# A 3125-node graph network on one core: additions taken off GpSimd, folds moved into a far branch, and a gather-fed product issued twice with one wait per tile

## The diff under test

1. In the typed messages each tile of a slot gets a semaphore of its own, and TensorE waits for one tile's gather ahead of that tile's product rather than for all four at once. From the second block of 28 groups on, each product is issued twice: first into columns 256 to 511 of the same bank, which nothing reads, then as before.
2. The folds leave both closings and are done in the far branch after its passes; so is the first shift of the relative targets. The value that decides on the branch is read ahead of the near pass.
3. GpSimd's additions of the normalized rows to X at the start of the first expert stage are gone. In the first closing VectorE computes a scale `rise` = rstd + 1, ScalarE rescales X in place with it for four of the five groups of tiles (20 activations), and VectorE adds the last group itself.
4. In the expert stage ScalarE's wait on `marked` comes later, and VectorE splits the first expert's weights ahead of the router's choice.

```diff
@@ -716,6 +728,10 @@
         def near_sums(j):
             return c.ps[4 + j % 2][0:WIN, 0:D]
 
+        def unread(j):
+
+            return c.ps[4 + j % 2][0:WIN, D:2 * D]
+
         def window(s, j):
...
@@ -774,7 +790,7 @@
                     for q in range(SUP):
                         pool.indirect_dma_start(G[:, j % n, q, :], None, c.table1,
                                                 bass.IndirectOffsetOnAxis(idx[:, j, q:q + 1], 0)).then_inc(
-                            s[f"G_in{j % n}"], 16)
+                            s[f"G_in{j % n}{q}"], 16)
 
         def pe_near(pe):
             n = NEAR_SLOTS
@@ -783,9 +799,11 @@
                 k, j, sup = a
                 _, onehot, _ = window(sems[0], j)
                 pe.wait_ge(sems[0]["hot_ready"], sup + 1)
-                pe.wait_ge(sems[0][f"G_in{j % n}"], (k * (SUPS // n) + j // n + 1) * 16 * SUP)
                 pe.wait_ge(kept, sup + 1)
                 for q in range(SUP):
+                    pe.wait_ge(sems[0][f"G_in{j % n}{q}"], (k * (SUPS // n) + j // n + 1) * 16)
+                    if not (isinstance(k, int) and k == 0):
+                        pe.matmul(unread(j), onehot[:, q, :], G[:, j % n, q, :], start=False, stop=False, skip_group_check=True)
                     last = pe.matmul(near_sums(j), onehot[:, q, :], G[:, j % n, q, :], start=q == 0, stop=q == SUP - 1)
                     if q == SUP - 1:
                         last.then_inc(sems[0]["sup_done"], 1)
...
@@ -928,14 +947,18 @@
                     attention.on_vector(dve, name, g, h, windows_added)
             (loop_beside(step, -lead, opening, aside) if s is sems[0] else loop(step, -lead))(dve)
 
-        def both(eng, one):
-
+        def both(eng, one, opening=None, ending=None):
+
+            more = eng.value_load(far_i[0:1, 0:1], min_val=0, max_val=1)
             one(eng, sems[0], 0)
-            more = eng.value_load(far_i[0:1, 0:1], min_val=0, max_val=1)
             with eng.If(more > 0):
                 eng.wait_ge(first_done, 1)
+                if opening:
+                    opening(eng)
                 with eng.Fori(0, PASSES - 1) as p:
                     one(eng, sems[1], p)
+                if ending:
+                    ending(eng)
 
         with nc.Block() as block:
             @block.sync
@@ -958,11 +981,19 @@
                     dve.wait_ge(s["added"], (p + 1) * NSUP + ACCS)
                     if s is sems[0]:
                         dve.sem_inc(first_done, 1)
-
-                    dve.tensor_scalar(rel[:, :], rel[:, :], -float(WIN if s is sems[0] else FAR_WIN), None,
-                                      ALU.add).then_inc(s["shifted"], 1)
+                    else:
+                        shift(dve, s, FAR_WIN, p)
+
+                def shift(dve, s, by, p):
+                    dve.tensor_scalar(rel[:, :], rel[:, :], -float(by), None, ALU.add).then_inc(s["shifted"], 1)
                     dve.wait_ge(s["shifted"], p + 1)
-                both(dve, one)
+
+                def fold(dve):
+                    for b in range(KB):
+                        here = c.agg[:, b, 0:NODES]
+                        dve.tensor_tensor(here, here, c.agg[:, b, WRAP:WRAP + NODES], ALU.add).then_inc(folded, 1)
+                    dve.wait_ge(folded, KB)
+                both(dve, one, lambda dve: shift(dve, sems[0], WIN, 0), fold)
 
             @block.scalar
             def _(act):
...
@@ -1718,10 +1750,6 @@
 
             @block.vector
             def _(dve):
-                def fold(g):
-                    cols = c.agg[:, :, g * GC:(g + 1) * GC]
-                    dve.tensor_tensor(cols, cols, c.agg[:, :, WRAP + g * GC:WRAP + (g + 1) * GC], ALU.add).then_inc(s["folded"], 1)
-
                 def add_sums(g):
                     for t in tiles(g):
                         dve.wait_ge(s["summed"], t + 1)
...
@@ -1767,27 +1794,26 @@
                     dve.wait_ge(s["const_made"], 2)
                     dve.memset(one_row[0:1, :], 1.0).then_inc(s["const_made"], 1)
                     dve.tensor_tensor(const[0:1, :], gb[0:1, 1, :], c.mix_c[0:1, :], ALU.add).then_inc(s["const_made"], 1)
-                fold(1)
                 add_sums(0)
                 if first:
-                    fold(2)
                     inner.factors(dve, 0)
                     for g in range(NG):
                         if g + 1 < NG:
                             add_sums(g + 1)
                         close(g)
-                        if g + 3 < NG:
-                            fold(g + 3)
                         if g + 1 < NG:
                             inner.factors(dve, g + 1)
                         outer.factors(dve, g)
+                        if g + 1 < NG:
+                            group = slice(g * GROUP, (g + 1) * GROUP)
+                            dve.tensor_scalar(rise[:, group], outer.rstd[:, group], 1.0, None, ALU.add).then_inc(s["risen"], 1)
                         if g > 1:
                             take(g - 2)
                     take(NG - 2)
+                    dve.wait_ge(s["rows"], NT)
+                    dve.tensor_tensor(grouped(c.X, NG - 1), grouped(c.X, NG - 1), grouped(c.C, NG - 1), ALU.add)
                 else:
                     for g in range(NG):
-                        if g + 2 < NG:
-                            fold(g + 2)
                         outer.factors(dve, g)
                         if g + 1 < NG:
                             add_sums(g + 1)
@@ -1813,6 +1839,12 @@
                     act.wait_ge(s["turned"], t + 1)
                     act.activation(c.CT[:, :, t * TP:(t + 1) * TP], turned_bank(t).rearrange("p (b n) -> p b n", b=KB),
                                    ACT.Copy).then_inc(s["kept"], 1)
+
+                def lift(g):
+
+                    act.wait_ge(s["risen"], g + 1)
+                    for t in tiles(g):
+                        act.activation(c.X[:, t, :], c.X[:, t, :], ACT.Identity, scale=rise[:, t:t + 1], bias=outer.shift[:, t:t + 1])
 
                 eps = c.eps[0:TP, :]
                 if first:
@@ -1825,6 +1857,8 @@
                         if g + 1 < NG:
                             scale_inner(g + 1)
                         rows(g)
+                        if g + 1 < NG:
+                            lift(g)
                 else:
                     outer.root(act, 0, eps)
                     for g in range(NG):
...
@@ -1983,13 +2016,6 @@
                 sp.wait_ge(rows_made, ROW_STEPS)
                 sp.dma_start(c.gint[:, 0, :], at_node[:, :]).then_inc(rows_stored, 16)
                 sp.wait_ge(rows_stored, 16)
-
-            @block.gpsimd
-            def _(pool):
-                pool.wait_ge(s["ct_low"], NG)
-                for g in range(NG):
-                    tiles = slice(g * GROUP, (g + 1) * GROUP)
-                    pool.tensor_tensor(c.X[:, tiles, :], c.X[:, tiles, :], c.C[:, tiles, :], ALU.add).then_inc(s["x_added"], 1)
 
             @block.tensor
             def _(pe):
@@ -2104,11 +2130,11 @@
                 act.wait_ge(s["shifted"], 1)
                 act.activation(L, L, ACT.Exp).then_inc(s["exped"], 1)
                 act.activation(ct_part(ct_hi, 1), ct_part(c.CT, 1), ACT.Copy).then_inc(s["ct_high"], 1)
-                act.wait_ge(s["marked"], 1)
                 act.wait_ge(s["b1_in"], 16)
                 weights(0, 0)
                 for g in range(2, NG):
                     act.activation(ct_part(ct_hi, g), ct_part(c.CT, g), ACT.Copy).then_inc(s["ct_high"], 1)
+                act.wait_ge(s["marked"], 1)
                 body(0, n_body == 1)
                 with act.Fori(1, n_body - 1) as b:
                     body(b, False)
@@ -2145,8 +2171,6 @@
                     dve.wait_ge(s["y_psum"], i + 1 + 2 * GROUP)
                     if q == 0:
                         dve.wait_ge(s["y_added"], i + 1)
-                        if isinstance(b, int) and b == 0 and v < NG:
-                            dve.wait_ge(s["x_added"], g + 1)
                     c.fence(dve)
                     dve.scalar_tensor_tensor(out=c.X[:, t, :], in0=c.ps[3 + q][0:TP, 0:D],
                                              scalar=c.gate[:, t, bass.ds(b * 2 + j, 1)], in1=c.X[:, t, :], op0=ALU.mult,
@@ -2193,8 +2217,8 @@
                 do(dve.reciprocal(inv[:, :], total[:, :]))
                 do(dve.tensor_tensor(L, L, bc(inv[:, :], 2, n_exp), ALU.mult))
                 ct_low(1)
+                weights(0, 0)
                 router.choose(dve, do, L, 2.0, (0,))
-                weights(0, 0)
                 ct_low(2)
                 router.choose(dve, do, L, 2.0, (1,))
                 ct_low(3)
```

More of the change, by code:

```diff
@@ L301, in stage_edges @@
         msg = sb("msg", [128, 2, D])
-        first_done, marked = c.sem(tag + "first_done"), c.sem(tag + "marked")
+        first_done, marked, folded = c.sem(tag + "first_done"), c.sem(tag + "marked"), c.sem(tag + "folded")
```

(14 more changed lines are left out.)

## What the kernel has to compute

```python
xn = _layernorm(x)
x = x + _L0_gnn_ref(xn, edge_index, edge_attr_64, ...) + _L0_mix_ref(xn[None], ...)[0]
x = x + _L0_ffn_ref(_layernorm(x)[None], ...)[0]      # out = tokens + sum of gated experts
xn = _layernorm(x)
x = x + _L1_gnn_ref(xn, L1_gnn_weight, edge_weight1, src, dst, edge_type_16) + _L1_mix_ref(xn[None], ...)[0]
x = x + _L1_ffn_ref(_layernorm(x)[None], ...)[0]

def _L1_gnn_ref(h, weight, norm, src, dst, rel_type):   # the typed messages
    transformed = jnp.einsum('ni,rio->rno', h, weight)
    msg = transformed[rel_type, src] * norm
    return jax.ops.segment_sum(msg, dst, num_segments=h.shape[0])
```

## The kernel as it stood

| | before |
|---|---|
| time, median of 3 (lowest to highest) | 4456.41 us (4449.63 to 4461.38) |
| profiled execution: time, span | 4448.47 us, 4446.7 us |
| busy: PE, PE weight loads, DVE | 3746.6 us (84%), 3097.2 us (70%), 2971.7 us (67%) |
| busy: ACT, POOL | 2097.1 us (47%), 2152.0 us (48%) |
| mean granted TensorE clock | 0.907 |
| DMA | 509.55 MB, mean 115 GB/s |
| products of the typed messages (L789), first to last start | 2372.3 to 3513.7 us |

### One profiled run, no edit

The page is one execution under the profiler, slowest core; times in us unless marked ns, Lnnn a source line. Parts: engine busy times, 40 slices in busy tenths (PEclk is TensorE's granted clock), DMA queues, the critical chain, the costliest instruction groups (busy, mean ns, idle before and its releaser), DMA issues. The chain is left out here.

```text
span 4446.7 us, 86094 instructions
## 1 busy us (share of the span) xinstructions
PE 3746.6 (84%) x22567; PEld 3097.2 (70%) x22567; DVE 2971.7 (67%) x6856; ACT 2097.1 (47%) x4956; POOL 2152.0 (48%) x2102
## 2 busy tenths in 40 slices
PE   7899999999999987998996865556555679999996
PEld 6798988989898986997883432323332468888885
DVE  7698988989898978555332333223222369999998
ACT  3465655656565644775222100000000258888884
POOL 0355555555555531000004666666666357777772
PEclk9899999999999997999997987777777679999998
DMA  4465555556565630003553333333323123332225
GB/s 139 133 176 170 174 174 170 176 168 177 173 177 168 177 106 20 19 16 103 181 184 122 90 90 90 91 90 92 90 88 92 50 75 73 73 77 66 72 50 130
DMA packets 224283, 509.55 MB, mean 115 GB/s; under 512 B 48712, under 2 KB 91331, under 8 KB 217714
## 3 DMA queue, kind: packets, MB, share of 16 engines
q0 software_dynamic: 116736, 313.66, 24.6%
q1 hardware_dynamic: 103677, 187.83, 14.5%
q10 hardware_dynamic: 3679, 5.79, 0.4%
HBM read 434.34 MB, written 72.75 MB: 114 GB/s over the span
## 5 line engine op out<-in xcount | busy, mean ns | idle before, releaser
L775 POOL DMA_INDIRECT big<-table,e_idx x784 | 751.6, 959 | 978.4 <-DVE e_idx L866 589.7
L357 POOL DMA_INDIRECT big<-table,e_idx x784 | 765.9, 977 | 853.9 <-issue 286.8
L2340 POOL DMA_INDIRECT g_S<-gsrc,g_idx x512 | 616.4, 1204 | 190.4 <-issue 162.3
L436 ACT ACTIVATE e_hT_hi<-psum 128x256 fp32r<-128x256 f32 x784 | 300.2, 383 | 590.8 <-PE psum L376 505.7
L469 DVE TENSOR_TENSOR big<-psum,big 128x512 f32<-128x512 f32 x784 | 539.4, 688 | 47.3 <-PE psum L369 17.8
L896 DVE TENSOR_TENSOR big<-big,psum 128x128 f32 x196 | 56.6, 289 | 754.9 <-PE psum L802 347.7
L825 ACT ACTIVATE e_sums_kept<-psum 64x256 f32<-64x256 f32 x196 | 70.3, 375 | 1040.4 <-DMA gint<-big 445.8
L387 PE MATMUL psum<-e_w_hi,e_hT_hi 128*128 128x256 f32 x1568 | 509.5, 325 | 0.1
L789 PE MATMUL psum<-big,e_near_hot 128*64 128x256 f32 x1568 | 493.6, 463 | 14.8 <-DMA big<-table,e_idx 14.8
L387 PE MATMUL psum<-e_w_hi,e_hT_lo 128*128 128x256 f32 x1568 | 443.7, 283 | 0.0
L802 PE MATMUL psum<-ident,e_sums_kept 64*128 64x64 f32 x392 | 73.5, 276 | 438.9 <-ACT e_sums_kept L825 317.0
(11 more groups left out here) (428 smaller groups left out, 9444.0 us busy)
## 6 DMA issues: line engine op xcount, KB each, us to landing
big<-in_attr_t SPq DMA_DIRECT2D x392, 128.0 KB
g_rest<-gpart SPq DMA_DIRECT2D x128, 256.0 KB
big<-table,e_idx POOLq DMA_INDIRECT x1568
table<-C SPq DMA_DIRECT2D x26, 896.0 KB
table<-n_rows SPq DMA_DIRECT2D x24, 896.0 KB
experts<-g_region SPq DMA_DIRECT2D x15, 560.0 KB
g_S<-gsrc,g_idx POOLq DMA_INDIRECT x512
table<-big SPq DMA_DIRECT2D x25, 224.0 KB
```

The source lines that it names most:

```text
L357: pool.indirect_dma_start(G[:, j % 2, q, :], None, table, bass.IndirectOffsetOnAxis(idx[:, j, q:q + 1], 0)).then_inc(s[f"G_in{j % 2}{q}"], 16)
L775: pool.indirect_dma_start(G[:, j % n, q, :], None, c.table1, bass.IndirectOffsetOnAxis(idx[:, j, q:q + 1], 0)).then_inc(s[f"G_in{j % n}"], 16)
L2340: pool.indirect_dma_start(S[:, j, q, :], None, c.gsrc, bass.IndirectOffsetOnAxis(idx[:, j, 0, q:q + 1], 0)).then_inc(w_in[j], 16)
```

## On the chip

The kernel needs nearly the same time, 0.36% more.

| | before | after |
|---|---|---|
| time, median of 14 (lowest to highest) | 4451.77 us (4445.3 to 4461.38) | 4467.14 us (4455.03 to 4482.82) |
| ratio, 95% interval | | 1.0036 (1.0022 to 1.0049) |
| profiled execution: span, mean granted clock | 4446.7 us, 0.907 | 4473.2 us, 0.939 |

The kernel became 16 us slower (4451.77 us x 0.0036); 4406 us had been forecast.

The account below looks back on a forecast made before the run. The prediction took the rate of the gathers to set the pace in the typed messages. Its terms summed as 4456 - 35 - 5 - 6 - 4 = 4406 us, range 4350 to 4490.

Parts of the forecast that it names:

- a higher clock gives 57 gathers in 80 us instead of 55: Typed messages: doubled products hold the clock near 0.9, so a group takes 5.61 us instead of 5.82; 35 us on 168 groups.
- the gathers set the pace: Typed messages: a group of four gathers takes 5.8 us, TensorE's eight matmul instructions 1.94 us at full clock, 3.67 behind pauses.
- strongest way to slower: Typed messages: pauses stay, doubled groups take 7.3 us there on some 35 groups; 125 us lost, 4530 us; slower 0.20.
- both closings and the experts: Closings: VectorE loses ten folds, 6 us gained; first expert stage: GpSimd's five additions go and weights split earlier, 4 us.
- The wait by tile: Typed messages: a group's first products run before its last gather lands; 5 us gained.
- that reading: Typed messages: after TensorE's pauses GpSimd stands still until TensorE has freed a slot; no separate size given.

## Afterwards

### Why the prediction was wrong

**The main cause of the slower time is the second product.** Put alone into the kernel before, it made that kernel 1.0046 (1.0029 to 1.0063) times as long; taken out of the changed kernel, it brought 1.0036 down to 0.9991 (0.9978 to 1.0004). Both say about 20 us. It bought nothing in return.

**The step that failed: a higher clock gives 57 gathers in 80 us instead of 55, 35 us in all.** The clock rose as forecast, from 0.70 to 0.89 in the stretch at 3132 us, and the gathers stayed at 55. The 57 were not a faster rate. They were added up from two windows of 40 us, 29 and 28, and a gather that lies across their border is counted in both. Asked for as one window, the same 80 us of the kernel before hold 56, the 80 us ahead of them 55, and later windows at a clock of 0.71 to 0.80 hold 54 to 58:

```profile
2372.00:2452.00 80.00, 52.18 (x55) 0.77 0.31 92
2452.00:2532.00 80.00, 53.00 (x56) 0.91 0.31 91
...
3052.00:3132.00 80.00, 51.84 (x54) 0.73 0.30 89
...
3372.00:3452.00 80.00, 54.57 (x58) 0.71 0.31 94
```

So I took a count and its scatter for an effect. The forecast had also said that the gathers set the pace and that TensorE needs only 1.94 us of the 5.8 us of a group; that was right in the main and should have ended the sum there. With three quarters of TensorE's products left out, and a clock of 0.56 in the stretch at 3132 us, the gathers of the typed messages took 1139.6 us, against 1147.2 us with all products on the same chip. The Trainium skill, "TensorE: Matmul & The Clock Gate", Part 1, says that the default state is the throttled one and activity releases it. The trace agrees: 0.56 with a quarter of the products, 0.70 with all, 0.89 with twice as many in the same stretch. In this stage the released clock was worth no time.

**The term that was missing: the drain.** Behind the last gather nothing hides TensorE's work, and the forecast had no term for it. In the changed kernel five groups were left there. TensorE took them up 4.3 us behind the last gather, behind a pause; the first took 5.7 us, the others 3.86 us each instead of 2.13 us, and the last product came 25.1 us behind the last gather instead of 9.0 us. With the last seven groups issued once the drain was 7.2 us, and the kernel 1.0018 (1.0004 to 1.0033) instead of 1.0036; these intervals overlap.

**The rest of the loss lies among the gathers.** GpSimd's idle time ahead of gathers between 2550 and 3500 us, by what ended it (us in total, times, longest), in the kernel before ("remote" is a semaphore signal whose sender the profile does not name):

```profile
POOL big L775 <- remote: 130.3, 44, 4.7
POOL big L775 <- PE psum L789: 14.3, 25, 3.7
```

With a quarter of the products:

```profile
POOL big L775 <- remote: 74.8, 30, 5.5
POOL big L775 <- PE psum L790: 64.3, 24, 9.4
```

In the changed kernel:

```profile
POOL big L791 <- remote: 109.4, 37, 3.8
POOL big L791 <- PE psum L807: 45.0, 35, 3.6
```

In the changed kernel with every product issued once:

```profile
POOL big L791 <- remote: 139.8, 48, 4.3
POOL big L791 <- PE psum L805: 10.2, 27, 1.1
```

The stops make 144.6 us in the kernel before and 154.4 us in the changed one. The later measurements, all on one chip, can be set side by side:

| kernels on that chip | TensorE's products | gathers, first to last | stops, 2550 to 3500 us |
|---|---|---|---|
| a quarter of the products | 183 us | 1139.6 us | 139.1 us |
| single products, three kernels | 486 to 498 us | 1147.2, 1149.9, 1150.2 us | 150.0, 148.6, 151.7 us |
| doubled products, two kernels | 915 and 937 us | 1161.9, 1162.4 us | 163.7, 164.2 us |

So TensorE's work does bear on the gathers, but weakly: some 300 us less of it took 8 to 11 us off them, and some 430 us more put 12 to 15 us on. Each row has one to three traces, so the sizes are rough; the order is the same in every trace of that chip. One such stop, in the changed kernel's timeline:

```profile
2907.54 0.95 POOL L791 DMA_INDIRECT big<-table,e_idx  x1 [0.30 <-issue]
...
2911.38 0.45 PE L820 MATMUL psum<-ident,e_sums_kept 64*128 64x64 f32 x2 [3.53 <-ACT e_sums_kept L843]
2911.55 0.94 POOL L791 DMA_INDIRECT big<-table,e_idx  x1 [3.07 <-remote]
```

GpSimd's gather at 2907.54 ended at 2908.49; TensorE's next work came at 2911.38, and GpSimd went on 0.17 us later. What the DMA engines moved meanwhile, 2908 to 2914 us in 40 slices of 0.15 us:

```profile
GB/s 191 137 300 109 0 0 0 27 246 191 300 110 0 0 0 0 0 0 0 0 0 0 0 0 0 0 0 0 0 0 0 0 0 0 137 164 246 191 137 0
```

The last data moved by 2909.8 us, 1.3 us behind the end of the gather's record; then the DMA engines stood still until 2913.1 us. A stop is thus not their limit of bandwidth: they ran empty, and only then did TensorE and GpSimd go on.

The forecast's strongest way to slower was a doubled group at the low clock behind each pause. Such groups exist, but its 125 us are not there: the whole cost of doubling is 20 us, drain included.

**The other terms were about right in the trace, and hardly show in the time.** For both closings and the experts the forecast had 10 us. The trace has 11.2 us in the first closing and the experts (6.7 and 4.5), and the second closing began 2.8 us sooner behind the last product (6.6 us instead of 9.4). ScalarE's added activations and VectorE's one addition in the first closing are these (busy us, mean ns, idle before):

```profile
L1847 ACT ACTIVATE X<-X,s_outer_arrays,s_rise 125x256 f32<-125x256 f32 x20 | 10.2, 591 | 0.0
...
L1814 DVE TENSOR_TENSOR X<-X,C 125x1280 f32<-125x1280 f32 x1 | 1.5, 1493 | 2.4 <-ACT C L1322 2.4
```

The 10.2 us of ScalarE did not lengthen the stretch, which shrank by 6.7 us. In time no gain is shown: with single products the changed kernel is 0.9991, 4 us off, and its interval reaches from 0.9978 to 1.0004. Where the rest of the trace's 14 us went is open. The wait by tile, taken as 5 us, is 0.9994 (0.9979 to 1.0009) alone, which is no difference that can be told.

**What stays open.** What makes GpSimd stop for 3 to 4 us, mostly after 16 or 20 gathers with single products. The number of slots does not: with four the gathers took 1149.9 us, with seven 1150.2 us on the same chip. TensorE's work moves the stops without removing them: with twice the products they came mostly after 12 or 16 gathers and were shorter, with a quarter after up to 32. They nearly always fall between whole groups of four, where the program has its wait for a slot that TensorE has freed. The forecast said that this is what GpSimd waits for, but the trace puts only 14.3 of the 144.6 us down to TensorE's products and the rest to a sender it doesn't name, so that reading is neither shown nor excluded. The Trainium skill, "Perfetto Trace Analysis", on DMA issued by GpSimd, says that the profiled end is that of writing the descriptors and not of the data movement. The trace agrees: in the 30 stops of over 2.5 us of the kernel before, data moved for 1.3 to 1.9 us past the end of the last gather's record, and the next gather came 1.4 to 3.2 us later still. Why the engines go on only when all gathers under way have landed, and why more work for TensorE lengthens this a little, was not isolated.

### What to carry to other kernels

Ahead of spending work to raise a clock, ask who waits for that engine: take most of its work out, and if the stage takes as long, the clock is worth nothing there. Filler work also costs wherever the stream that hides it has ended; leave it out of the last groups. A rate read from a short window needs the scatter of such windows beside it before it is multiplied by all the groups of a stage, and counts of adjoining windows should not be added, since what crosses the border is counted twice.

### What the runs showed of the hardware

- With a quarter of the products and a granted clock of 0.56 to 0.61, seven windows of 80 us held 51 to 58 gathers, 55.0 in the mean; with twice the products in the changed kernel and 0.88 to 0.94 each of the same windows held 55 (52 to 55 with the second product alone in the kernel before).
- GpSimd issued gathers of 128 KB 1.25 us apart while it ran (0.95 us busy, 0.30 us between), and stops of up to 4.7 us, 144.6 us in 950 us, brought the mean to 1.46 us (652 gathers in the kernel before). Seven slots or four made no difference (1150.2 and 1149.9 us for 784 gathers).
- In these stops the DMA engines ran empty: in the kernel before data moved for 1.3 to 1.9 us past the end of the last gather's record, and GpSimd's next gather came 1.4 to 3.2 us after that (30 stops).
- The second product went into the unread half of a bank whose other half was being summed, and cost no more than the first: a group of eight matmul instructions more took 3.86 us instead of 2.13, 0.216 us each.
